# Four-field products from pair 10 on, with five groups added by accumulating DMAs

### What is the reference?

```python
e = stack([tbl_f[ids[:, f]] for f in range(32)], axis=1)        # 512 x 32 x 64
row, col = triu_indices(32, k=1)                                # 496 pairs of fields
z = einsum('bni,oni,bno->bn', e[:, row], kernel, e[:, col])     # kernel: 64 x 496 x 64, z: 512 x 496
h = concatenate([z, dense_ctx], axis=1)                         # 512 x 512
h = maximum(h @ W_top1 + b_top1, 0)
h = maximum(h @ W_top2 + b_top2, 0)
y = h @ W_top3                                                  # 512 x 1
```

### What does the change do?

`QUAD_FROM` goes from 12 to 10, so groups of four fields begin at couple 50. There are 46 groups, 18 of them of four fields, still 128 couples and four chunks of 32 rows. The first couples of the 18 groups are 50, 54, 58, 64, 68, and then 72, 76, ... 122 as before. The additions of the first five are made by DMAs that accumulate, issued by GpSimd ahead of gathers 84, 88, 92, 98 and 102, each over 128 partitions x 2048 columns (1 MB). The other 13 groups are added by GpSimd as before. TensorE sums group 54's and 58's products in the burst behind couple 71, 64's and 68's in the one behind couple 81.

```diff
-QUAD_FROM = 12
+QUAD_FROM = 10
...
+ADD_BEHIND = [84, 88, 92, 98, 102]
+BY_DMA = len(ADD_BEHIND)
...
+        added_by_dma = [sem(f"added_by_dma_{i}") for i in range(H_RING // 2)]
...
         def wait_for_addition(engine, d):
-            engine.wait_ge(added, 2 * (d + 1))
+            if d < BY_DMA:
+                engine.wait_ge(added_by_dma[d % (H_RING // 2)], 16 * (d // (H_RING // 2) + 1))
+            else:
+                engine.wait_ge(added, 2 * (d - BY_DMA + 1))
...
             pool.wait_ge(ids_arrived, 16)
+
+            def add_by_dma(d):
+                first = GROUPS[QUAD_GROUPS[d]][0]
+                to, of = home(first), home(first + 2)
+                pool.wait_ge(prod_done, first + 4)
+                pool.dma_start(prod[:, to:to + 2, :], half[:, of:of + 2, :], accum_op=ALU.add).then_inc(
+                    added_by_dma[d % (H_RING // 2)], 16)
+
             for i, f in enumerate(GATHERED_FIELDS):
                 for t in range(NB):
                     at = i * NB + t
+                    if at in ADD_BEHIND:
+                        add_by_dma(ADD_BEHIND.index(at))
                     nc.gpsimd.indirect_dma_start(
...
-            for g in QUAD_GROUPS:
+            for g in QUAD_GROUPS[BY_DMA:]:
```

### Where does the old version spend its time?

One profiled execution on the slowest core, in us unless ns is written; L12 is line 12 of the kernel. 1 busy time (PEld: TensorE's weight loads), 2 busy tenths in 40 slices (PEclk: granted clock), 3 DMA queues, 4 the chain that ended last, 5 costly groups with the idle time before them and its releaser, 6 DMA issues.

```text
span 240.1 us, 2851 instructions
## 1 busy us (share of the span) xinstructions
PE 231.7 (96%) x1138; PEld 79.9 (33%) x1138; DVE 171.0 (71%) x182; ACT 18.7 (8%) x31; POOL 169.4 (71%) x134
## 2 busy tenths in 40 slices
PE   7799999888989999999999999999999999999996
PEld 3333342333333333333333333323323323233341
DVE  2899439668668787878878878998998898920011
ACT  2500010000000010000000100000001000000121
POOL 4799777777777777777777767898959888940000
PEclk9999999999999999999999999999999999999999
DMA  2794125525115233422397130440200000000000
GB/s 63 170 272 150 60 55 131 154 63 166 28 36 154 81 103 101 126 66 76 108 361 189 29 117 0 141 121 1 90 0 0 3 0 0 0 0 3 0 0 0
DMA packets 10565, 19.32 MB, mean 80 GB/s; under 512 B 3645, under 2 KB 3901, under 8 KB 10424
## 3 DMA queue, kind: packets, MB, share of 16 engines
q1 hardware_dynamic: 7224, 15.72, 21.8%
q0 software_dynamic: 3328, 3.41, 6.5%
HBM read 15.45 MB, written 0.00 MB: 64 GB/s over the span
## 4 chain that ended last, share of the span: by engine, by line
PE 93%; DMA 3%; ACT 1%; issue 1%; DVE 1%; SPq 0%; DVEq 0%
PE t_ps L474 51%; PE z_ps L432 20%; PE tr_ps L418 7%; PE t_ps L489 4%; PE tr_ps L407 3%; PE t_ps L517 3%; PE z_ps L418 3%; DMA const<-consts 3%; PE tr_ps L489 2%; ACT e_pair L324 1%; PE z_ps L524 1%; DMA idx<-ids 1%; DVE half L389 1%; PE tr_ps L493 0%; SPq L261 0%
## 5 line engine op out<-in xcount | busy, mean ns | idle before, releaser
L302 POOL DMA_INDIRECT rows<-table,idx x104 | 108.5, 1043 | 33.8 <-issue 31.4
L474 PE MATMUL t_ps<-e_pair,k_sb 64*128 64x512 f32 x512 | 125.6, 614 | 3.1 <-ACT e_pair L324 2.7
L389 DVE TENSOR_TENSOR prod<-t_ps,e_pair 128x1024 f32<-128x1024 f32 x76 | 88.6, 1218 | 31.5 <-PE t_ps L474 29.6
L474 PEld LDWEIGHTS t_ps<-e_pair,k_sb 64*128 64x128 f32 x512 | 44.2, 186 | 77.1 <-issue 32.5
L311 POOL TENSOR_TENSOR prod<-prod,half 128x1024 f32<-128x1024 f32 x26 | 60.7, 2367 | 9.6 <-DVE half L389 9.6
L432 PE MATMUL z_ps<-prod,const 128*32 128x512 f32 x408 | 49.0, 598 | 0.0
L389 DVE TENSOR_TENSOR half<-t_ps,e_quad 128x1024 f32<-128x1024 f32 x26 | 30.6, 1216 | 3.9 <-PE t_ps L474 3.8
L389 DVE TENSOR_TENSOR prod<-t_ps,e_quad 128x1024 f32<-128x1024 f32 x26 | 30.5, 1215 | 1.7 <-PE t_ps L474 1.7
L432 PEld LDWEIGHTS z_ps<-prod,const 128*32 128x32 f32 x408 | 10.7, 109 | 33.9 <-issue 23.7
L356 DVE TENSOR_SCALAR e_quad<-prod,row_numbers 125x512 f32<-125x512 f32 x48 | 19.3, 484 | 3.3 <-ACT prod L317 3.3
L324 ACT COPY e_pair<-tr_ps 128x512 f32<-128x512 f32 x14 | 8.2, 587 | 122.8 <-PE tr_ps L407 106.9
(11 more groups left out here) (30 smaller groups left out, 33.4 us busy)
## 6 DMA issues: line engine op xcount, KB each, us to landing
k_sb<-kernel_t SPq DMA_DIRECT2D x16, 512.0 KB, 3.7
e_quad<-e_pair SPq DMA_DIRECT2D x56, 64.0 KB, 2.0
rows<-table,idx POOLq DMA_INDIRECT x104, 2.4
half<-table SPq DMA_DIRECT2D x6, 250.0 KB
w_sb<-w SPq DMA_DIRECT2D x1, 1024.0 KB
w_sb<-w SPq DMA_DIRECT2D x1, 512.0 KB
dense_sb<-dense_t SPq DMA_DIRECT2D x1, 256.0 KB
const<-consts SPq DMA_DIRECT2D x1, 125.0 KB, 6.4
```

What stands on the lines that cost most here:

```text
L302: nc.gpsimd.indirect_dma_start(out=rows[:, i // 2, t, EMBED * (i % 2):EMBED * (i % 2 + 1)], out_offset=None, in_=tables[f], in_offset=bass ...
L389: nc.vector.tensor_tensor(ring[:, home(k)].rearrange("p (n b) -> p n b", n=2), t_ps[:, k % T_RING], meets, ALU.mult).then_inc(prod_done, 1)
L474: last = nc.tensor.matmul(t_ps[:, k % T_RING, bank, :], k_sb[side, k % (K_RING * K_GROUP), :], e_pair[side, pair, :], start=True, stop=True)
```

### What were the times without the change?

| | |
|---|---|
| Time, median of 3 runs | 242.89 us (242.40 to 243.16) |
| The profiled execution | 241.95 us, span 240.1 us |
| TensorE busy | 231.7 us (96%), granted clock 1.0 throughout |
| VectorE busy | 171.0 us (71%) |
| GpSimd busy | 169.4 us (71%): 108.5 us of gathers, 60.7 us of 26 additions |
| ScalarE busy | 18.7 us (8%) |
| DMA | 19.32 MB, mean 80 GB/s |
| Chain that ended last | TensorE 93%: `t_ps` products 51%, `z_ps` sums 20% |

### What was expected?

The prediction took TensorE to set the pace: minus 4.6 us of sums plus about 7 us of standing for the fifth transfer gave 2.3 us slower, 244.9 us, range 240.0 to 249.0 (slower 0.55).

### Faster or slower?

Slower: a run takes 2.3% more time than it did.

| | before | after |
|---|---|---|
| Time, median | 242.64 us (4 runs, 242.23 to 243.16) | 248.00 us (4 runs, 247.72 to 249.09) |
| Ratio, 95% interval | | 1.0228 (1.0189 to 1.0267) |
| The profiled execution | 241.95 us, span 240.1 us | 248.26 us, span 246.2 us |
| TensorE busy | 231.7 us (96%) | 230.0 us (93%), granted clock 0.979 |
| GpSimd busy | 169.4 us | 172.3 us |

The account below looks back on a forecast made before the run.

Parts of the forecast that it names:

- Five sums fewer, 4.6 us off: TensorE's path: 51 groups become 46, so five sums of 0.93 us from couples 50 to 71 go, saving 4.6 us.
- GpSimd issues the fifth transfer at 145.5: GpSimd's queue: behind 18 gathers and four transfers at 1.25 us each from 118.1, the fifth is issued at 145.5.
- It lands 5.9 to 9.4 us after issue, likeliest 7.5: DMA: the fifth 1 MB transfer takes 5.9 us, or 9.4 counting the destination's read; it lands at 151.4 to 154.9, likeliest 153.
- TensorE stands once, behind couple 81, for about 7 us: TensorE reaches the fifth transfer's sum at about 147 and waits until it lands, adding about 7 us.
- GpSimd's own additions are early enough: GpSimd's own additions begin near 149.5 instead of 145.32 and finish near 210, early enough.

### Why was the prediction wrong in size?

The cause of the slowdown is the accumulating transfers: each takes all sixteen DMA engines for 5.0 us, twice a copy's time, and five of them beside the loads keep the engines full from 120 to 155 us, so they land 12.3 to 14.9 us after issue and TensorE stands at three sums. With the five additions left out the kernel took 239.3 us; with them it took 248.0. In the profiled executions, 9.7 us apart, 8.6 are the growth of three stops in VectorE's timeline, and 1.05 are there before the first transfer. (About 1.6 of the 8.6 are TensorE at its lower clock behind the second stop.) With the same transfers copying, or accumulating half of the bytes, the engines' time was about half (13.2 in place of 25.1 us) and the kernel took 242.1 and 242.4. The forecast was 2.3 us slower (244.9); measured were 5.4 (248.0).

**Five sums fewer, 4.6 us off.** The mechanism held, the size was high: 3.4 us came out (242.7 to 239.3, with the additions left out). The forecast let TensorE set the pace, with four couples' products and one sum in 3.63 + 0.93 us, 1.14 a couple. VectorE takes 1.13 us a couple (its starts in pairs 2.26 us apart), so that it sets the pace wherever TensorE has no sum to do; and behind couple 71 three groups are summed at once, which VectorE feels as a stop of 1.7 us. That these two make up the missing 1.2 us was not tested by a run.

**GpSimd issues the fifth transfer at 145.5.** Nearly right: 143.42, at 1.0 us an issue where 1.25 was estimated. (The sum is 118.1 + 27.5 = 145.6.) The first was issued at 116.34, behind a wait of 1.36 us for VectorE that the forecast did not have. With the transfers put 4 to 8 gathers further ahead the third still landed at 141.3 us, and the kernel took 247.3 us, 4.8 more than before in place of 5.4: the place in GpSimd's queue was hardly a limit.

**It lands 5.9 to 9.4 us after issue, likeliest 7.5. This step failed.** The duration of one transfer with little beside it was about right: with the layer weights moved out of the way the fifth landed in 7.5 us, and a plain copy of 1 MB in 5.8. But the sum costed the transfer as if the engines were free, and never added up their work: five transfers at 5.0 us are 25 us, and gathers, kernel tiles and 1.9 MB of weights share the same stretch. The fifth was issued while the fourth, issued 6.2 us earlier and landing 14.9 us after its issue, was still under way, and took 14.7 us, to 158.15 and not 153. Beside the transfers the kernel tiles' median time to landing rose from 3.7 to 5.5 us. The Trainium skill, page "DMA: Bandwidth & Descriptors", section "SWDGE vs HWDGE vs iDMA", says that an engine round-robins between the software and the hardware queues that feed it; the rise fits that, but it does not show the order in which packets were taken. The same page's fit in "Anatomy of one DMA — SWDGE (gpsimd) path", 2.0 us plus bytes over 436 GB/s, makes 4.4 us of 1 MB as an estimate; the shortest copy measured here took 5.8 and the shortest accumulation 7.5, and the measurements decide.

**TensorE stands once, behind couple 81, for about 7 us.** This failed with it: TensorE stands three times. The sums behind couples 63 and 71 wait for the first and third transfer too, and VectorE's stops there were 2.8 and 4.2 us longer than without transfers; these cost more than the third, 1.6. The forecast only looked at the last transfer, whose place seemed worst. Its reckoning of where TensorE would be was good: without transfers it began the sums behind couple 81 at 147.8 us, forecast 147. (By its own times the standing is 153 - 147 = 6 us, and the sum took about 7.) That the forecast came within 3.1 us is in part luck: one stop of 7 us stands in it for three that cost 8.6.

**GpSimd's own additions are early enough.** Right: they begin at 149.63 (forecast 149.5), and in the kernel after nothing waits for them.

**The collision with the weights** was not in the forecast. With the weights loaded behind couple 88 instead of 56 the kernel took 246.1 us, 1.9 less, about a third of the loss. With the transfers issued earlier as well it took 246.15 us (3.7 more than the kernel before beside it).

What stays open: with early issue and late weights together I had expected 242.5 us at most and measured 246.15. The engines were full there without the weights too (share 1.06 and 0.99 from 125 to 145 us), and the third transfer took 14.2 us. How these 3.7 us divide between the transfers waiting on one another and the slowest of the sixteen engines was not tried.

### What carries over to other kernels?

Moving an addition from an engine to accumulating DMAs moves its cost to the DMA engines: count their time (here 5.0 us of all sixteen for 1 MB, twice a copy) over the whole stretch together with every load in it, before looking at the latency of one. If the sum comes near the length of the stretch, issuing earlier mostly lengthens the wait (here from 12.6 to 15.1 us for the third transfer). And check every consumer of such a transfer, not only the last: each short deadline stops the pipe by itself, and where the next engine has little slack (1.13 against 1.14 us a couple) a stop is not made up: the 9.65 us that the kernel was behind after its third stop were still there at the end.

### What did the runs show of the hardware?

- An accumulating DMA held the engines about twice as long as a copying one: 5.0 against 2.6 us a megabyte over sixteen engines, 0.63 against 0.31 us for an 8 KB packet; 512 KB accumulated cost as much as 1 MB copied (13.2 us for five).
- GpSimd was held 1.01 us by the issue of an accumulating transfer and 0.59 by that of a copy (medians).
- After a stop TensorE's granted clock could fall: in the kernel after TensorE worked on the sums until 138.9 us and stood idle for 2.38 us, and its clock was 0.66 from 140 to 145 us and 0.50 from 141.5 to 144.8, the lower of its two levels (1.2 in place of 2.4 GHz). The 16 matmul records of the next sums took 3.53 us. With half of the bytes TensorE stood idle for 2.37 us at the same place, the clock stayed at 1.0 and the same sums took 1.92 us. So 1.6 of the 5.95 us that VectorE stopped there are the clock, and what decided whether it fell is not shown. With the copying transfers it fell too (idle 2.40 us, 3.41 us for these sums), which is about the difference between VectorE's stop of 5.81 us with them and of 4.29 with half of the bytes. No transfer time shows this part of the loss.
- One early gather can hold GpSimd for long: 9.59 us in the kernel before, 6.42 after, 6.42 with half of the bytes and 14.34 in the profile with the weights later, against 1.31 us at most for every other gather, also in the other four profiles; all while VectorE built its one-hot rows with tensor_scalar instructions. It can decide when the first transfer is issued (122.1 us in the profile with 14.34, 116.1 to 116.7 in the others). The Trainium skill, page "SBUF — State Buffer", section "Who interferes with whom", says that VectorE in a two-port mode and GpSimd lock each other out of a shared pair of ports; that it is this lock was not tried here, and other gathers in the same stretch passed in 1.28 us.
